# Score and transposed score banks as tiles of 1024 columns in an attention and FFN kernel

## The chip, the cores and the metric

One core of a Trainium2 chip runs the whole kernel. The metric is the device time of one execution in microseconds (us). Engines: PE (TensorE matmul), PEld (its weight load), DVE (VectorE), ACT (ScalarE), POOL (GpSimd), SP (SyncE, which issues DMAs).

## What is computed

```python
x = x + tanh(g_xattn) * attention(layernorm(x), ctx, ctx, Wq, bq, Wk, bk, Wv, bv, Wo, bo)   # 32 query heads, 8 key heads, head 32
x = x + tanh(g_ffn) * ffn(layernorm(x), gate_w, base_w, base_b, lora_A, lora_B)             # top 2 of 8 LoRA experts
# x, ctx: (8, 256, 1024) float32
# attention: scores = einsum(q, k) * scale; w = softmax(scores); y = einsum(w, v)
```

Every large product is made of three fp32r passes (high by high, high by low, low by high part).

## The kernel before

Stage A (to about 580 us) is the attention of all 8 batches, stage B the output projection and the FFN. Batches run as a first one, a `Fori` loop over the six in the middle, and a last one. A **unit** is one batch `b` and one key head `s` with its G = 4 query heads: 64 units, named here by their place s' = 0 to 7 in the batch. The loop body of step s works on three units at once: it makes the scores of the next unit `n1`, the exps of unit (b, s), and the product with V (`pv`) of the unit before, `u1`. Each engine has its own program in its own order; semaphores alone join them.

PE's order in a step: `scores(n1, 0)`, `scores(n1, 1)`, half a query projection (`q_proj`, 12 matmuls), `scores(n1, 2)`, `scores(n1, 3)`, `pv(u1)`, the other half of `q_proj`, `maxima_t(n1)`, `scores_t(s, 0)`, `scores_t(s, 1)`, a key/value piece (`kv_piece`, 12 matmuls), `scores_t(s, 2)`, `scores_t(s, 3)`. In the step s = 4 (which makes the scores of s' = 5) 8 transposes of the next batch's x (`x_transpose`, L627) stand where the first half of `q_proj` does, and in the step s = 5 (scores of s' = 6) two halves of `q_proj` stand there.

- `scores` f = 0 to 3 (L663): two matmuls of 256 columns each into PSUM bank `sc[f % 2]`. f = 2 waits until the maximum of f = 0 is taken, f = 3 until that of f = 1 is.
- `score_max` (DVE, L1111): one maximum over 128x512 per f. `maxima` (L1123, L1125) splits the eight maxima of a unit in two parts; `maxima_t` (PE) transposes them into `sc[0]`, `maxima_out` (ACT) copies them out and `maxima_in` sends them by DMA from ACT's queue into rows 96 and 97 of `Qstack`, where they are subtracted by the next product itself.
- `scores_t` f = 0 to 3 (L681): one matmul of 512 columns each into bank `tb[f % 2]`. f = 2 waits until the exp of f = 0 has read its bank, f = 3 until that of f = 1 has.
- `exps` (ACT, L916): one Exp over 128x512 per f, out of `tb` into `probT`. `add_chunks` (POOL, L542) adds two halves of `probT` per pair of heads, for the sums that `pv` makes with ones (L698).
- DVE's order in a step: four `score_max`, `maxima`, `y_out` (L1131, L1135), `q_lo` (L1082); in some steps also `x_lo` (L1103), `ln_stats` (L1094), `k_lo`, `v_evac`. In the step s = 4 two `x_lo` stand between the second and the third `score_max`.
- ACT's order: `q_hi` (L907), `maxima_out` (L925), four exps, the issue of `maxima_in`. POOL: two `add_chunks`, and in steps 0 and 1 `ctx_lo` (L533).
- SP sends queries and keys through DRAM: `queries_out`, `queries_in`, `keys_in` (L356 into `Kstack`).

Of the kernel before, what the change touches and what calls it, by code (L numbers as in the profile page):

```python
# [36 lines left out]
KV = NKV * DH  # L37
TC = T // P
# [8 lines left out]
DMA = 16  # L47


S_FILLS = 4  # L50
E_FILLS = 4
ROWS = 96
ROWS_M = ROWS + 2
X_FILLS = 4
# [3 lines left out]
AHEAD = 4  # L58
# [10 lines left out]
def unit(b, s):  # L69

    return NKV * b + s
# [12 lines left out]
def build(nc, x, ctxT, wq, wkv, wo, fwT, lbT, bq, bk, bv, bo, bb, gx, gf, out):  # L84
    ctx_ = ExitStack()
    with ctx_:
# [40 lines left out]
        negmax = sb(ctx_, "negmax", [P, 2, 2, G])  # L127
# [49 lines left out]
        def bank(name):  # L177
            return ctx_.enter_context(nc.psum_tensor(name, [P, 512], F32))

        pj = [bank("pj0"), bank("pj1")]  # L180
        sc = [bank("sc0"), bank("sc1")]
        tb = [bank("tb0"), bank("tb1")]
        kvb = bank("kvb")
        pvb = bank("pvb")

# [36 lines left out]
        s_full = sem("s_full")  # L222
        max_ok = sem("max_ok")
# [3 lines left out]
        st_full = sem("st_full")  # L227
# [270 lines left out]
        def _(pool):  # L498
# [37 lines left out]
            def add_chunks(b, s, pair):  # L536

                if pair == 0 and not (isinstance(b, int) and b == 0 and s == 0):
                    pool.wait_ge(pv_full, unit(b, s))
                pool.wait_ge(exp_ok, E_FILLS * unit(b, s) + 2 * pair + 2)  # L540
                g = slice(2 * pair, 2 * pair + 2)
                nc.gpsimd.tensor_tensor(psum_k[:, g, :], probT[:, s % 2, 0, g, :], probT[:, s % 2, 1, g, :],  # L542
                                        ALU.add).then_inc(pk_ok, 1)
# [46 lines left out]
        def _(pe):  # L590
# [57 lines left out]
                if half == 1:  # L648
                    last.then_inc(pj_full, 1)

            def scores(b, s, f, mt_wait=False):

                qc, pair = f // 2, f % 2
                if f == 0:
                    pe.wait_ge(qs_ld[s % 2], STACK * DMA * (4 * b + s // 2 + 1))
                if f == 0 and s % 4 == 0:
                    pe.wait_ge(ks_ld[s // 4], STACK * DMA * (b + 1))
                if not (isinstance(b, int) and b == 0 and s == 0 and f < 2):
                    pe.wait_ge(max_ok, S_FILLS * unit(b, s) + f - 1)
                if f == 0 and mt_wait:  # L660
                    pe.wait_ge(mt_ok, unit(b, s))
                for i in range(2):
                    last = nc.tensor.matmul(sc[f % 2][:, i * T:(i + 1) * T],  # L663
                                            Qstack[0:ROWS, s % AHEAD, 2 * pair + i, qc * P:(qc + 1) * P],
                                            Kstack[0:ROWS, s, :], start=True, stop=True)
                last.then_inc(s_full, 1)

# [3 lines left out]
                nc.tensor.transpose(sc[0][0:2 * TC * G, 0:P], mx[:, s % 2].rearrange("p h c -> p (h c)").bitcast(F32),  # L671
                                    ident[:]).then_inc(mt_full, 1)

            def scores_t(b, s, f):

                pair, kc = f // 2, f % 2
                if f == 0:
                    pe.wait_ge(m_ld[s % 2], 2 * DMA * (4 * b + s // 2 + 1))
                if not (isinstance(b, int) and b == 0 and s == 0 and f < 2):
                    pe.wait_ge(exp_ok, E_FILLS * unit(b, s) + f - 1)  # L680
                nc.tensor.matmul(tb[f % 2][:], Kstack[0:ROWS_M, s, kc * P:(kc + 1) * P],  # L681
                                 Qstack[0:ROWS_M, s % AHEAD, 2 * pair:2 * pair + 2, :].rearrange("p g t -> p (g t)"),
                                 start=True, stop=True).then_inc(st_full, 1)

            def pv(b, s):

# [52 lines left out]
                kv_piece(0, i)  # L739
            pe.wait_ge(one_ok, 3)  # L740
            scores(0, 0, 0)
            scores(0, 0, 1)
            kv_piece(0, 4)
            scores(0, 0, 2)
            scores(0, 0, 3)
            kv_piece(0, 5)
            maxima_t(0, 0)
            kv_piece(0, 6)
# [1 line left out]
            def batch(b, first, last):  # L750
                for s in range(NKV):
                    u1 = unit_before(b, s, 1, first)
                    n1 = unit_after(b, s, last)
                    if n1:
                        scores(*n1, 0, last or first and s == 0)
                        scores(*n1, 1)
                    if s < XT_STEP:
                        q_proj(b, s + AHEAD, 0)
                    elif last:
                        o_half(0, 0, (s - XT_STEP) // 2, pj, (2 * (s % 2),))  # L760
                    elif s == XT_STEP:
                        x_transpose(b + 1, 0)
                        x_transpose(b + 1, 1)
                    elif s == XT_STEP + 1:
                        q_proj(b + 1, 0, 1)
                        q_proj(b + 1, 1, 0)
                    else:
                        q_proj(b + 1, s - XT_STEP, 0)
                    if n1:
                        scores(*n1, 2)  # L770
                        scores(*n1, 3)
                    if s == XT_STEP and not last:
                        kv_piece(b + 1, s - 1)
                        x_transpose(b + 1, 2)
                        x_transpose(b + 1, 3)
                    if u1:
                        pv(*u1)
                    if last:
                        scores_t(b, s, 0)
                        scores_t(b, s, 1)  # L780
                        if s < XT_STEP:
                            q_proj(b, s + AHEAD, 1)
                        else:
                            o_half(0, 0, (s - XT_STEP) // 2, pj, (2 * (s % 2) + 1,))
                        if n1:
                            maxima_t(*n1)
                        if s == 0:
                            kv_piece(b, KV_PIECES - 1)
                        scores_t(b, s, 2)
                        scores_t(b, s, 3)  # L790
                        continue
                    if s < XT_STEP:
                        q_proj(b, s + AHEAD, 1)
                    elif s > XT_STEP:
                        q_proj(b + 1, s - XT_STEP, 1)
                    maxima_t(*n1)
                    scores_t(b, s, 0)
                    scores_t(b, s, 1)
                    if s == 0:
                        kv_piece(b, KV_PIECES - 1)  # L800
                    elif s == XT_STEP:
                        q_proj(b + 1, 0, 0)
                    else:
                        kv_piece(b + 1, s - 1)
                    scores_t(b, s, 2)
                    scores_t(b, s, 3)

            all_batches(pe, batch)

# [77 lines left out]
        def _(act):  # L887
# [19 lines left out]
                nc.scalar.activation(Qhl[:, m % AHEAD, HI, :], pj[m % 2][:, 0:T], ACT.Identity,  # L907
                                     bias=bq_sb[:, m:m + 1]).then_inc(qhi_ok, 1)

            def exps(b, s, f):  # L910

                pair, kc = f // 2, f % 2
                if f == 0 and not (isinstance(b, int) and b == 0 and s < 2):
                    act.wait_ge(pv_full, unit(b, s) - 1)
                act.wait_ge(st_full, E_FILLS * unit(b, s) + f + 1)
                nc.scalar.activation(probT[:, s % 2, kc, 2 * pair:2 * pair + 2, :].rearrange("p g t -> p (g t)"),  # L916
                                     tb[f % 2][:], ACT.Exp, scale=SCALE).then_inc(exp_ok, 1)

            def maxima_out(b, s):

# [66 lines left out]
            def batch(b, first, last):  # L987
                for s in range(NKV):
# [12 lines left out]
                            x_hi(b + 1, f)  # L1001
                    if last:
                        exps(b, s, 0)
                        exps(b, s, 1)
                    for q in q_made(b, s, last):
                        q_hi(*q)
                    if n1:
                        maxima_out(*n1)
                    if not last:
                        exps(b, s, 0)  # L1010
                        exps(b, s, 1)
                    exps(b, s, 2)
                    exps(b, s, 3)
                    if n1:
                        maxima_in(*n1)
                    if s < 2 and not last:
# [46 lines left out]
        def _(dve):  # L1063
# [40 lines left out]
                                        xnT[:, HI, 2 * f:2 * f + 2, :].rearrange("p k t -> p (k t)").bitcast(F32),  # L1104
                                        ALU.subtract).then_inc(pj_free, 1)

            def score_max(b, s, f):

                qc, pair = f // 2, f % 2
                dve.wait_ge(s_full, S_FILLS * unit(b, s) + f + 1)  # L1110
                nc.vector.tensor_reduce(negmax[:, s % 2, qc, 2 * pair:2 * pair + 2],  # L1111
                                        sc[f % 2][:].rearrange("p (g k) -> p g k", g=2), axis=AX.X, op=ALU.max,
                                        negate=True).then_inc(max_ok, 1)

            def maxima(b, s):

# [77 lines left out]
            def batch(b, first, last):  # L1194
                for s in range(NKV):
# [3 lines left out]
                        v_evac(b)  # L1199
                    if n1:  # L1200
                        score_max(*n1, 0)
                        score_max(*n1, 1)
                    if s == XT_STEP and not last:
                        x_lo(b + 1, 0)
                        x_lo(b + 1, 1)
                    if n1:
                        score_max(*n1, 2)
                        score_max(*n1, 3)
                        maxima(*n1)
                    if s in (3, 5) and not last:  # L1210
                        k_lo(b + 1, (s - 3) // 2)
# [196 lines left out]
```

## Time and profile before

| what | value |
|---|---|
| median of 3 runs | 1004.73 us (999.21 to 1004.79) |
| the profiled execution | 1004.0 us |
| its span in the trace | 1002.2 us |
| PE busy | 968.6 us |
| DVE busy | 657.9 us |
| ACT busy | 303.7 us |
| mean granted TensorE clock | 0.988 |

The span is the profiled stretch of the execution; what lies around it is 1.8 us. Matmuls overlap each other, so PE's busy time is the time in which at least one ran. A timeline row gives start, length, engine, line, operation, operands, and how many instructions of one kind it joins; in brackets how long the engine sat idle before it, and whom it waited for.

### The profile page before, as it was taken

The numbers are of one execution on the slowest core, as the hardware profiler recorded it, in microseconds if no ns is written. First come the engines' busy times: TensorE is split into PE (matmuls) and PEld (weight loads), VectorE is DVE, ScalarE is ACT, GpSimd is POOL, SyncE is SP. The second block draws the span as 40 slices with busy tenths as digits, with TensorE's granted clock in tenths as the row PEclk, the third lists the DMA queues.
The fourth block names the chain that finished last, engine by engine and source line by source line (L and its number), as shares of the span: only waits on it lengthen the run. The fifth ranks groups of instructions, "written<-read, shape, count | busy, mean of one in ns | idle before, by whom it ended". The sixth has DMA issues, their size and how long they took to land.

```text
span 1002.2 us, 19526 instructions
## 1 busy us (share of the span) xinstructions
PE 968.6 (97%) x7056; PEld 848.9 (85%) x7056; DVE 657.9 (66%) x1200; ACT 303.7 (30%) x561; POOL 242.7 (24%) x228
## 2 busy tenths in 40 slices
PE   7999999999999999999988798999999999999997
PEld 6888878888888888888876487999999999999997
DVE  4587787877877868778778786455445554444543
ACT  5344453443543534535435351110011111001100
POOL 3453443533524435235233310000000000000000
PEclk7999999999999999999999999999999999999999
DMA  9744453535435435354375631111111111111111
GB/s 303 228 144 121 155 176 107 193 97 169 158 121 189 137 113 187 95 189 157 118 216 169 234 137 64 63 63 63 63 46 54 47 63 47 57 63 63 63 43 43
DMA packets 97408, 120.70 MB, mean 120 GB/s; under 512 B 9312, under 2 KB 80096, under 8 KB 96864
## 3 DMA queue, kind: packets, MB, share of 16 engines
q1 hardware_dynamic: 95328, 119.74, 37.1%
q10 hardware_dynamic: 2048, 0.53, 0.3%
q8 instruction: 21, 0.34, 0.1%
q14 instruction: 11, 0.09, 0.0%
HBM read 81.96 MB, written 37.75 MB: 119 GB/s over the span
## 4 chain that ended last, share of the span: by engine, by line
PE 80%; DVE 9%; DMA 7%; issue 2%; SPq 1%; ACT 1%; ACTq 0%; DVEq 0%
PE sc L718 17%; PE pj L646 14%; PE pj L835 13%; PE kvb L835 6%; PE sc L663 5%; PE pvb L694 5%; PE tb L681 5%; PE kvb L611 4%; PE kvb L607 2%; DMA q_scratch<-Qhl 2%; PE pvb L698 2%; DMA Kstack<-k_scratch 2%; DVE rsum L1131 2%; PE pj L870 2%; DMA Qstack<-mT 2%
## 5 line engine op out<-in xcount | busy, mean ns | idle before, releaser
L542 POOL TENSOR_TENSOR psum_k<-probT 128x512 f32<-128x512 f32 x128 | 169.1, 1323 | 312.4 <-ACT probT L916 312.4
L1111 DVE TENSOR_REDUCE negmax<-sc 128x2 f32<-128x512 f32 x256 | 164.7, 685 | 85.0 <-PE sc L663 84.8
L646 PE MATMUL pj<-xnT,W_hi 128*128 128x256 f32 x1024 | 193.6, 289 | 0.6 <-issue 0.6
L646 PEld LDWEIGHTS pj<-xnT,W_hi 128*128 128x128 f32 x1024 | 158.9, 191 | 21.7 <-issue 20.7
L916 ACT ACTIVATE probT<-tb 128x512 f32<-128x512 f32 x256 | 137.2, 585 | 68.4 <-PE tb L681 68.4
L718 PE MATMUL sc<-W_hi,yhl 128*128 128x512 f32 x480 | 154.6, 398 | 0.0
L646 PE MATMUL pj<-xnT,W_lo 128*128 128x256 f32 x512 | 143.5, 283 | 0.2 <-DVE W_lo L1139 0.2
L835 PE MATMUL pj<-Wb_hi,x2T 128*128 128x386 f32 x512 | 134.0, 342 | 0.0
L1131 DVE RECIPROCAL rsum<-pvb 128x256 f32<-128x256 f32 x64 | 111.8, 1747 | 3.5 <-PE pvb L698 3.5
L718 PEld LDWEIGHTS sc<-W_hi,yhl 128*128 128x128 f32 x480 | 90.0, 187 | 21.7 <-issue 0.4
L646 PEld LDWEIGHTS pj<-xnT,W_lo 128*128 128x128 f32 x512 | 97.2, 191 | 0.4 <-DVE W_lo L1139 0.4
L663 PE MATMUL sc<-Kstack,Qstack 96*128 96x256 f32 x512 | 89.1, 292 | 8.1 <-DMA Kstack<-k_scratch 3.2
L718 PE MATMUL sc<-W_lo,yhl 128*128 128x512 f32 x240 | 94.8, 395 | 0.0
L663 PEld LDWEIGHTS sc<-Kstack,Qstack 96*128 96x128 f32 x512 | 74.8, 191 | 22.7 <-issue 11.3
L575 POOL TENSOR_TENSOR veps<-mv,eps 128x1 f32<-128x1 f32 x16 | 3.0, 190 | 375.6 <-DVE mv L1247 375.6
L835 PEld LDWEIGHTS pj<-Wb_hi,x2T 128*128 128x128 f32 x512 | 93.2, 188 | 0.5
L681 PE MATMUL tb<-Qstack,Kstack 98*128 98x512 f32 x256 | 87.2, 422 | 5.9 <-DMA Qstack<-mT 5.9
L907 ACT ACTIVATE Qhl<-pj,bq_sb 128x256 fp32r<-128x256 f32 x64 | 30.4, 475 | 192.7 <-PE pj L646 192.7
L835 PE MATMUL pj<-Wb_lo,x2T 128*128 128x386 f32 x256 | 84.5, 339 | 0.0
L835 PE MATMUL kvb<-Wb_hi,x2T 128*128 128x388 f32 x256 | 67.8, 340 | 2.4 <-DVE x2T L1266 1.6
L694 PE MATMUL pvb<-probT,V 128*32 128x256 f32 x1024 | 68.5, 385 | 0.0
L1171 DVE TENSOR_TENSOR x<-x,bias 128x1024 f32<-128x1024 f32 x16 | 19.6, 1225 | 63.5 <-DMA x<-x 63.4
(120 smaller groups left out, 1513.9 us busy)
## 6 DMA issues: line engine op xcount, KB each, us to landing
Qstack<-q_scratch SPq DMA_DIRECT2D x192, 128.0 KB, 2.6
q_scratch<-Qhl SPq DMA_DIRECT2D x64, 256.0 KB, 2.1
xb<-x SPq DMA_DIRECT2D x16, 512.0 KB, 5.2
ctxb_raw<-ctxT SPq DMA_DIRECT2D x16, 512.0 KB, 4.7
yT_scratch<-y_sb SPq DMA_DIRECT2D x64, 128.0 KB, 1.7
yraw<-yT_scratch SPq DMA_DIRECT2D x16, 512.0 KB, 4.8
x<-x SPq DMA_DIRECT2D x16, 512.0 KB, 3.3
out<-x SPq DMA_DIRECT2D x16, 512.0 KB, 2.6
```

The source lines that it names most:

```text
L542: nc.gpsimd.tensor_tensor(psum_k[:, g, :], probT[:, s % 2, 0, g, :], probT[:, s % 2, 1, g, :], ALU.add).then_inc(pk_ok, 1)
L611: last = nc.tensor.matmul(kvb[:, c * KV:(c + 1) * KV], ctxb[x_][:, k, c * P:(c + 1) * P], Wkv[w][:, k, KV:2 * KV], **flags)
L646: last = nc.tensor.matmul(pj[m % 2][:, 0:T], W1[w][:, k, m * P:(m + 1) * P], xnT[:, h, k, :], start=k == 0 and w == HI and h == HI, stop=k ...
L663: last = nc.tensor.matmul(sc[f % 2][:, i * T:(i + 1) * T], Qstack[0:ROWS, s % AHEAD, 2 * pair + i, qc * P:(qc + 1) * P], Kstack[0:ROWS, s, ...
L681: nc.tensor.matmul(tb[f % 2][:], Kstack[0:ROWS_M, s, kc * P:(kc + 1) * P], Qstack[0:ROWS_M, s % AHEAD, 2 * pair:2 * pair + 2, :].rearrange ...
L694: nc.tensor.matmul(pvb[DH * g:DH * (g + 1), 0:T], V[:, kc, s * DH:(s + 1) * DH], probT[:, s % 2, kc, g, :], start=kc == 0, stop=kc == TC - 1)
L718: last = nc.tensor.matmul(banks[h][:], yhl[:, c, y_, k, :], W1[w][:, k, h * 512:(h + 1) * 512], start=k == 0 and y_ == HI and w == HI, sto ...
L835: last = nc.tensor.matmul(f_bank[g][:, 0:F_AT[g + 1] - F_AT[g]], x2T[:, a, k, :], Wb[w][:, k, F_AT[g]:F_AT[g + 1]], start=k == 0 and (a, w ...
L907: nc.scalar.activation(Qhl[:, m % AHEAD, HI, :], pj[m % 2][:, 0:T], ACT.Identity, bias=bq_sb[:, m:m + 1]).then_inc(qhi_ok, 1)
L916: nc.scalar.activation(probT[:, s % 2, kc, 2 * pair:2 * pair + 2, :].rearrange("p g t -> p (g t)"), tb[f % 2][:], ACT.Exp, scale=SCALE).th ...
L1111: nc.vector.tensor_reduce(negmax[:, s % 2, qc, 2 * pair:2 * pair + 2], sc[f % 2][:].rearrange("p (g k) -> p g k", g=2), axis=AX.X, op=ALU.max,
L1131: nc.vector.reciprocal(rsum[:], pvb[:, T:2 * T]).then_inc(rs_ok, 1)
```

## The change

The two score banks become one PSUM tile `scw` of 1024 columns, and the two transposed score banks one tile `tbw`; `sc` and `tb` are now views of their halves, so that stage B is the same. `S_FILLS` and `E_FILLS` go from 4 to 2. `scores(b, s, qc)` makes all four matmuls of a query chunk behind one wait for the maximum of the chunk before, and raises one semaphore at the end; `score_max` takes one maximum over 128x1024. `scores_t(b, s, pair)` makes both matmuls of a pair behind one wait, and `exps` takes one Exp over 128x1024. The order of the matmuls on PE and what stands between them are the same.

```diff
-S_FILLS = 4
-E_FILLS = 4
+S_FILLS = 2
+E_FILLS = 2
...
-        sc = [bank("sc0"), bank("sc1")]
-        tb = [bank("tb0"), bank("tb1")]
+        scw = ctx_.enter_context(nc.psum_tensor("sc", [P, 1024], F32))
+        tbw = ctx_.enter_context(nc.psum_tensor("tb", [P, 1024], F32))
+        sc = [scw[:, 0:512], scw[:, 512:1024]]
+        tb = [tbw[:, 0:512], tbw[:, 512:1024]]
...
-                pool.wait_ge(exp_ok, E_FILLS * unit(b, s) + 2 * pair + 2)
+                pool.wait_ge(exp_ok, E_FILLS * unit(b, s) + pair + 1)
...
-            def scores(b, s, f, mt_wait=False):
+            def scores(b, s, qc, mt_wait=False):
...
-                    pe.wait_ge(max_ok, S_FILLS * unit(b, s) + f - 1)
+                    pe.wait_ge(max_ok, S_FILLS * unit(b, s) + qc)
...
-                for i in range(2):
-                    last = nc.tensor.matmul(sc[f % 2][:, i * T:(i + 1) * T],
-                                            Qstack[0:ROWS, s % AHEAD, 2 * pair + i, qc * P:(qc + 1) * P],
+                for g in range(G):
+                    last = nc.tensor.matmul(scw[:, g * T:(g + 1) * T],
+                                            Qstack[0:ROWS, s % AHEAD, g, qc * P:(qc + 1) * P],
                                             Kstack[0:ROWS, s, :], start=True, stop=True)
                 last.then_inc(s_full, 1)
...
-            def scores_t(b, s, f):
+            def scores_t(b, s, pair):
...
-                    pe.wait_ge(exp_ok, E_FILLS * unit(b, s) + f - 1)
-                nc.tensor.matmul(tb[f % 2][:], Kstack[0:ROWS_M, s, kc * P:(kc + 1) * P],
-                                 Qstack[0:ROWS_M, s % AHEAD, 2 * pair:2 * pair + 2, :].rearrange("p g t -> p (g t)"),
-                                 start=True, stop=True).then_inc(st_full, 1)
+                    pe.wait_ge(exp_ok, E_FILLS * unit(b, s) + pair)
+                for kc in range(TC):
+                    last = nc.tensor.matmul(tb[kc], Kstack[0:ROWS_M, s, kc * P:(kc + 1) * P],
+                                            Qstack[0:ROWS_M, s % AHEAD, 2 * pair:2 * pair + 2, :].rearrange("p g t -> p (g t)"),
+                                            start=True, stop=True)
+                last.then_inc(st_full, 1)
...
-            def exps(b, s, f):
+            def exps(b, s, pair):
...
-                nc.scalar.activation(probT[:, s % 2, kc, 2 * pair:2 * pair + 2, :].rearrange("p g t -> p (g t)"),
-                                     tb[f % 2][:], ACT.Exp, scale=SCALE).then_inc(exp_ok, 1)
+                nc.scalar.activation(probT[:, s % 2, :, 2 * pair:2 * pair + 2, :].rearrange("p k g t -> p k (g t)"),
+                                     tbw[:].rearrange("p (k n) -> p k n", k=TC), ACT.Exp, scale=SCALE)\
+                    .then_inc(exp_ok, 1)
...
-                nc.vector.tensor_reduce(negmax[:, s % 2, qc, 2 * pair:2 * pair + 2],
-                                        sc[f % 2][:].rearrange("p (g k) -> p g k", g=2), axis=AX.X, op=ALU.max,
-                                        negate=True).then_inc(max_ok, 1)
+                nc.vector.tensor_reduce(negmax[:, s % 2, qc, :], scw[:].rearrange("p (g k) -> p g k", g=G),
+                                        axis=AX.X, op=ALU.max, negate=True).then_inc(max_ok, 1)
```

## Rows read from the trace of the kernel before

**Rows 1.** The page: PE's busy time, and the clock over 40 slices.

```profile
PE 968.6 (97%) x7056; PEld 848.9 (85%) x7056; DVE 657.9 (66%) x1200; ACT 303.7 (30%) x561; POOL 242.7 (24%) x228
PEclk7999999999999999999999999999999999999999
```

**Rows 2.** Busy time by stretch: one batch; PE, PEld, DVE, ACT, POOL, clock, DMA.

```profile
301.00:367.00 66.00, 65.59 (x600) 56.03 (x600) 52.33 (x86) 28.83 (x58) 26.53 (x22) 1.00 0.47 148
```

**Rows 3.** Idle time (us, times) before L663, then before L1111, by releaser.

```profile
  DVE negmax L1111: 9.4, 20
...
  PE sc L663: 84.8, 86
```

**Rows 4.** Timeline, unit s' = 0 of the fifth batch: scores and their maxima.

```profile
301.66 0.41 PE L663 MATMUL sc<-Kstack,Qstack 96*128 96x256 f32 x2
302.02 0.28 PE L663 MATMUL sc<-Kstack,Qstack 96*128 96x256 f32 x1
302.11 1.29 DVE L1111 TENSOR_REDUCE negmax<-sc 128x2 f32<-128x512 f32 x2 [1.63 <-PE sc L663]
303.44 0.55 PEld L663 LDWEIGHTS sc<-Kstack,Qstack 96*128 96x128 f32 x4
```

**Rows 5.** DVE's groups by form: busy us, mean ns, idle before them.

```profile
L1111 DVE TENSOR_REDUCE negmax<-sc 128x2 f32<-128x512 f32 x256 | 164.7, 685 | 85.0 <-PE sc L663 84.8
...
L1139 DVE TENSOR_TENSOR ctxb_lo<-ctxb_raw,ctxb_hi 128x1024 fp32r<-128x1024 f32 x2 | 2.4, 1222 | 0.3 <-ACT ctxb_hi L944 0.3
L1139 DVE TENSOR_TENSOR Wkv_lo<-Wkv_raw,Wkv_hi 128x2048 fp32r<-128x2048 f32 x1 | 2.3, 2292 | 0.4 <-ACT Wkv_hi L944 0.4
```

**Rows 6.** Timeline, unit s' = 5: scores around the x transposes.

```profile
342.55 0.28 PE L663 MATMUL sc<-Kstack,Qstack 96*128 96x256 f32 x1
342.63 1.29 DVE L1111 TENSOR_REDUCE negmax<-sc 128x2 f32<-128x512 f32 x2 [1.30 <-PE sc L663]
343.44 0.19 PEld L663 LDWEIGHTS sc<-Kstack,Qstack 96*128 96x128 f32 x1
343.98 0.19 PEld L663 LDWEIGHTS sc<-Kstack,Qstack 96*128 96x128 f32 x1 [0.24 <-DVE negmax L1111]
```

**Rows 7.** Timeline, units s' = 2 to 4: late maxima and the wait for keys.

```profile
320.24 2.38 POOL L533 TENSOR_TENSOR ctxb_lo<-ctxb_raw,ctxb_hi 128x1024 fp32r<-128x1024 f32 x1 [0.33 <-ACT ctxb_hi L944]
321.15 1.51 DVE L1123 CAST mx<-negmax 128x8 fp32r<-128x8 f32 x1
326.55 2.57 DVE L1111 TENSOR_REDUCE negmax<-sc 128x2 f32<-128x512 f32 x4
327.88 0.19 PEld L663 LDWEIGHTS sc<-Kstack,Qstack 96*128 96x128 f32 x1 [0.30 <-DVE negmax L1111]
330.53 1.25 SPq L356 DMA_DIRECT2D Kstack<-k_scratch  x3
334.18 0.75 PE L663 MATMUL sc<-Kstack,Qstack 96*128 96x256 f32 x4 [0.28 <-DMA Kstack<-k_scratch]
334.85 1.28 DVE L1111 TENSOR_REDUCE negmax<-sc 128x2 f32<-128x512 f32 x2
336.08 0.30 PEld L663 LDWEIGHTS sc<-Kstack,Qstack 96*128 96x128 f32 x2
```

**Rows 8.** Timeline, scores_t and exps of a unit, and the longest pair of exps.

```profile
307.42 0.39 PE L681 MATMUL tb<-Qstack,Kstack 98*128 98x512 f32 x1
307.81 1.05 ACT L916 ACTIVATE probT<-tb 128x512 f32<-128x512 f32 x2
308.97 0.19 PEld L681 LDWEIGHTS tb<-Qstack,Kstack 98*128 98x128 f32 x1
348.71 1.09 ACT L916 ACTIVATE probT<-tb 128x512 f32<-128x512 f32 x2
```

**Rows 9.** ACT's groups by form, columns as in rows 5.

```profile
L916 ACT ACTIVATE probT<-tb 128x512 f32<-128x512 f32 x256 | 137.2, 585 | 68.4 <-PE tb L681 68.4
...
L944 ACT ACTIVATE ctxb_hi<-ctxb_raw 128x1024 fp32r<-128x1024 f32 x16 | 16.8, 1058 | 7.8 <-issue 6.9 <-DMA ctxb_raw<-ctxT 0.8
```

More of the change, by code:

```diff
@@ L649, in q_proj @@
                     last.then_inc(pj_full, 1)
-            def scores(b, s, f, mt_wait=False):
-                qc, pair = f // 2, f % 2
-                if f == 0:
+            def scores(b, s, qc, mt_wait=False):
+                if qc == 0:
                     pe.wait_ge(qs_ld[s % 2], STACK * DMA * (4 * b + s // 2 + 1))
-                if f == 0 and s % 4 == 0:
+                if qc == 0 and s % 4 == 0:
                     pe.wait_ge(ks_ld[s // 4], STACK * DMA * (b + 1))
-                if not (isinstance(b, int) and b == 0 and s == 0 and f < 2):
-                    pe.wait_ge(max_ok, S_FILLS * unit(b, s) + f - 1)
-                if f == 0 and mt_wait:
+                if not (isinstance(b, int) and b == 0 and s == 0 and qc == 0):
+                    pe.wait_ge(max_ok, S_FILLS * unit(b, s) + qc)
+                if qc == 0 and mt_wait:
                     pe.wait_ge(mt_ok, unit(b, s))
-                for i in range(2):
-                    last = nc.tensor.matmul(sc[f % 2][:, i * T:(i + 1) * T],
-                                            Qstack[0:ROWS, s % AHEAD, 2 * pair + i, qc * P:(qc + 1) * P],
+                for g in range(G):
+                    last = nc.tensor.matmul(scw[:, g * T:(g + 1) * T],
+                                            Qstack[0:ROWS, s % AHEAD, g, qc * P:(qc + 1) * P],
                                             Kstack[0:ROWS, s, :], start=True, stop=True)
@@ L672, in maxima_t @@
                                     ident[:]).then_inc(mt_full, 1)
-            def scores_t(b, s, f):
-                pair, kc = f // 2, f % 2
-                if f == 0:
+            def scores_t(b, s, pair):
+                if pair == 0:
                     pe.wait_ge(m_ld[s % 2], 2 * DMA * (4 * b + s // 2 + 1))
-                if not (isinstance(b, int) and b == 0 and s == 0 and f < 2):
-                    pe.wait_ge(exp_ok, E_FILLS * unit(b, s) + f - 1)
-                nc.tensor.matmul(tb[f % 2][:], Kstack[0:ROWS_M, s, kc * P:(kc + 1) * P],
-                                 Qstack[0:ROWS_M, s % AHEAD, 2 * pair:2 * pair + 2, :].rearrange("p g t -> p (g t)"),
-                                 start=True, stop=True).then_inc(st_full, 1)
+                if not (isinstance(b, int) and b == 0 and s == 0 and pair == 0):
+                    pe.wait_ge(exp_ok, E_FILLS * unit(b, s) + pair)
[4 more added lines that the diff above has]
+                last.then_inc(st_full, 1)
             def pv(b, s):
@@ L741, in _ @@
             scores(0, 0, 0)
+            kv_piece(0, 4)
             scores(0, 0, 1)
-            kv_piece(0, 4)
-            scores(0, 0, 2)
-            scores(0, 0, 3)
             kv_piece(0, 5)
@@ L755, in batch @@
                         scores(*n1, 0, last or first and s == 0)
-                        scores(*n1, 1)
                     if s < XT_STEP:
@@ L769, in batch @@
                     if n1:
-                        scores(*n1, 2)
-                        scores(*n1, 3)
+                        scores(*n1, 1)
                     if s == XT_STEP and not last:
@@ L779, in batch @@
                         scores_t(b, s, 0)
-                        scores_t(b, s, 1)
                         if s < XT_STEP:
@@ L788, in batch @@
                             kv_piece(b, KV_PIECES - 1)
-                        scores_t(b, s, 2)
-                        scores_t(b, s, 3)
+                        scores_t(b, s, 1)
                         continue
@@ L797, in batch @@
                     scores_t(b, s, 0)
-                    scores_t(b, s, 1)
                     if s == 0:
@@ L804, in batch @@
                         kv_piece(b + 1, s - 1)
-                    scores_t(b, s, 2)
-                    scores_t(b, s, 3)
+                    scores_t(b, s, 1)
             all_batches(pe, batch)
@@ L908, in q_hi @@
                                      bias=bq_sb[:, m:m + 1]).then_inc(qhi_ok, 1)
-            def exps(b, s, f):
-                pair, kc = f // 2, f % 2
-                if f == 0 and not (isinstance(b, int) and b == 0 and s < 2):
+            def exps(b, s, pair):
+                if pair == 0 and not (isinstance(b, int) and b == 0 and s < 2):
                     act.wait_ge(pv_full, unit(b, s) - 1)
-                act.wait_ge(st_full, E_FILLS * unit(b, s) + f + 1)
-                nc.scalar.activation(probT[:, s % 2, kc, 2 * pair:2 * pair + 2, :].rearrange("p g t -> p (g t)"),
-                                     tb[f % 2][:], ACT.Exp, scale=SCALE).then_inc(exp_ok, 1)
+                act.wait_ge(st_full, E_FILLS * unit(b, s) + pair + 1)
+                nc.scalar.activation(probT[:, s % 2, :, 2 * pair:2 * pair + 2, :].rearrange("p k g t -> p k (g t)"),
+                                     tbw[:].rearrange("p (k n) -> p k n", k=TC), ACT.Exp, scale=SCALE)\
+                    .then_inc(exp_ok, 1)
             def maxima_out(b, s):
@@ L1003, in batch @@
                         exps(b, s, 0)
-                        exps(b, s, 1)
                     for q in q_made(b, s, last):
@@ L1010, in batch @@
                         exps(b, s, 0)
-                        exps(b, s, 1)
-                    exps(b, s, 2)
-                    exps(b, s, 3)
+                    exps(b, s, 1)
                     if n1:
@@ L1105, in x_lo, with score_max @@
                                         ALU.subtract).then_inc(pj_free, 1)
-            def score_max(b, s, f):
-                qc, pair = f // 2, f % 2
-                dve.wait_ge(s_full, S_FILLS * unit(b, s) + f + 1)
-                nc.vector.tensor_reduce(negmax[:, s % 2, qc, 2 * pair:2 * pair + 2],
-                                        sc[f % 2][:].rearrange("p (g k) -> p g k", g=2), axis=AX.X, op=ALU.max,
-                                        negate=True).then_inc(max_ok, 1)
+            def score_max(b, s, qc):
+                dve.wait_ge(s_full, S_FILLS * unit(b, s) + qc + 1)
+                nc.vector.tensor_reduce(negmax[:, s % 2, qc, :], scw[:].rearrange("p (g k) -> p g k", g=G),
+                                        axis=AX.X, op=ALU.max, negate=True).then_inc(max_ok, 1)
             def maxima(b, s):
@@ L1201, in batch @@
                         score_max(*n1, 0)
-                        score_max(*n1, 1)
                     if s == XT_STEP and not last:
@@ L1206, in batch @@
                     if n1:
-                        score_max(*n1, 2)
-                        score_max(*n1, 3)
+                        score_max(*n1, 1)
                         maxima(*n1)
```

## The prediction

> **What bounds the kernel now.** I read the page first, then busy time by stretch, then who waits at the two lines that the change touches, then the timeline of one unit of each place s'. On the page PE is busy for 97% of the span, its clock full in every slice but the first [rows 1]. Over one batch of stage A it is busy 65.59 of 66.00 us, DVE 52.33, ACT 28.83 [rows 2]. So PE sets the time of stage A: a wait put into its queue is paid unless a wait that is there already swallows it, and what other engines save is worth only what PE now waits for them. That is little: PEld sat idle 9.4 us in 20 places for maxima, while DVE sat idle 84.8 us ahead of them, waiting for PE [rows 3]. DVE is late in a few units and early in the others.
>
> What the reader is to see in the timeline of one unit is how little time the two banks leave. The first two matmuls of the scores end at 302.07 and DVE begins at 302.11; its two maxima last until 303.40; PE loads the weights of the third pair at 303.44, and of the fourth two loads later, 0.24 on (the last four matmuls follow 0.12 us apart, as 301.66, 301.78, 301.90, 302.02 do) [rows 4]. So the third pair needs only the maximum of f = 0, done at about 302.79, and has 0.65 us to spare; the fourth has about 0.28.
>
> **The change, part by part.**
>
> *The price of one wide maximum.* A maximum over 512 columns takes 0.685 us; DVE passes over 1024 columns take 1.222 and over 2048 take 2.292, so 512 columns more cost 0.535 [rows 5]. One over 1024 is then 0.685 + 0.535 = 1.22 us. No row shows it from PSUM across two banks. From below it can't be under the pure streaming of 1024 columns, 2.292 - 1.222 = 1.07; from above it should not exceed the two that it replaces, 1.29 [rows 4]. I take 1.22, since the two rows that differ in width alone give it. So DVE saves only 0.07 us per pair of maxima: the second already starts while the first is ending.
>
> *What the one wait does to PE.* The maximum now begins when all four matmuls are done, at 302.02 + 0.28 = 302.30 in place of 302.07, and all four matmuls of the next chunk wait until it ends. 302.30 + 0.04 to start + 1.22 + 0.06 until PE loads (343.92 to 343.98, where a load did wait for a maximum [rows 6]) = 303.62, and PE was ready at 303.44. PE waits 0.18 us where it waited nothing. Half of `q_proj` is the cover, and it is too short by that much. Behind the waiting matmul stands all of PE's queue: the scores, `pv`, `q_proj`, `scores_t`; DVE and ACT wait for these, so the whole step moves by 0.18.
>
> By place in the batch:
> - s' = 0, 1 and 7 look like rows 4: 7, 8 and 7 units (the very first, and s' = 7 of the last batch, have slack). 22 x 0.18 = 4.0 us.
> - s' = 5: between the chunks stand 8 transposes, shorter than `q_proj`. The fourth matmul ends at 342.83, the maximum at 342.83 + 0.04 + 1.22 = 344.09, the load comes at 344.15, and that for the last two matmuls 0.24 later, at 344.39. Before, it came at 343.98, after a wait of 0.24 [rows 6]. Loss 0.41, seven times: 2.9 us.
> - s' = 2 loses 0.18 too, and at s' = 3 DVE is late. But DVE's lateness there comes from elsewhere: its small copy at 321.15 lasts 1.51 us, to the end of POOL's 2.38 us pass, and DVE starts four maxima back to back at 326.55 [rows 7]. That time doesn't move, so PE, late by 0.18, finds DVE as far on: 326.55 + 1.22 + 0.06 = 327.83, two loads later 328.07, against 327.88. The 0.19 since s' = 2 is met at s' = 4, where PE waits 0.28 us for `Kstack`, whose transfer is issued at 330.53 behind the same late DVE work [rows 7]. It is swallowed: 0.
> - s' = 4: the maxima begin at 334.85 and PE loads at 336.08 [rows 7]. DVE, whose chain there did get 0.18 later at s' = 2, begins at 335.03; + 1.22 + 0.06 = 336.31. Loss 0.23, seven times: 1.6 us.
> - s' = 6 has two halves of `q_proj` as cover: 0. In the rest of the last batch PE waits for new weights and for DVE in any case; I allow 0.3 us there, two such waits that aren't met.
>
> Sum: 4.0 + 2.9 + 1.6 + 0.3 = 8.8 us.
>
> *The exps.* `scores_t` of pair 1 waits for the whole exp of pair 0. Its second matmul ends at 307.81, and PE loads the next at 308.97 [rows 8]. The pair of exps takes 1.05 us [rows 8], ACT's pass over 1024 columns 1.058, one exp over 512 0.585 [rows 9]. A second half behind a first adds 1.05 - 0.585 = 0.465, so from below the wide one can't be under twice that, 0.93; from above it is the longest pair, 1.09 [rows 8]. I take 1.05, on which the pair and the wide pass agree: 307.81 + 0.04 + 1.05 + 0.06 = 308.96 against 308.97. It fits with 0.01 us: 0. The cover is the `kv_piece`; with 1.09 PE would wait 0.03 in some 55 units, 1.7 us. The last exp of a unit ends about 0.2 us later, as it starts behind both matmuls; `pv` is a whole half of `q_proj` and the scores away. `maxima_in` is issued from ACT's queue as the exps are handed over, so its DMAs keep their place.
>
> *Nothing else moves.* PE has the same 4 + 4 and 2 + 2 matmuls in the same order, and stage B the same instructions. Two waits and two increments fewer per unit on PE are worth 0: loads follow each other at 0.12 us across the old wait [rows 4].
>
> The Trainium skill ("Perfetto Trace Analysis", section "Optimizing Scalar/DVE Operations") says that grouping into larger operations raises throughput if the engine is saturated, and that an engine which isn't, but causes bubbles on others, may do better with its instructions broken up. By its first half the sum here would be a gain, by its second a loss; the rows put this kernel in the second, as DVE idles ahead of the maxima.
>
> Against the profiled execution's 1004.0 us (1002.2 of span, 1.8 around it) the sum gives 1004.0 + 8.8 = 1012.8 us. The median of the three runs is 1004.73, within 0.1% of it. I predict **1012.5**.
>
> **The rivals.**
>
> *Merging saves nothing (slower still).* A maximum across two banks lasts 1.29, an exp 1.09, as the pairs do. Then each of the 36 places (22 + 7 + 7) loses 0.07 more, 2.5 us, and the exps bring in their 1.7: 1012.8 + 2.5 + 1.7 = 1017. For it: nothing in the trace shows one instruction over two banks. Against it: passes on SBUF pay their fixed part once [rows 5].
>
> *The wait hardly binds (no change).* A maximum of 1.07 us, streaming alone. s' = 0, 1, 7 lose 0.03, s' = 4 0.08, s' = 5 0.27: 0.7 + 0.6 + 1.9 = 3.2, or 1007; if more of it is met by waits further on, 1004.5. For it: the wait for `Kstack` shows that delays can vanish [rows 7]. Against it: there is one such wait per batch, and PE is busy for 65.59 of 66.00 us [rows 2].
>
> *Faster.* DVE sets the pace in the late units, and each pair of maxima frees it 0.07 us earlier. The most it could give is all that PE waits for maxima, 9.4 us [rows 3]: 995. It decides if DVE is still at work when the fourth matmul ends; that holds at s' = 3 [rows 7] and in two units of the last batch only, and even there the last two matmuls go in 0.24 behind the first two instead of beside DVE's second maximum, which costs more than 0.07. The rule of larger operations that the Trainium skill gives ("Perfetto Trace Analysis", "Optimizing Scalar/DVE Operations") would come out this way.
>
> **How the numbers follow.** Forecast (1009 to 1015.5) 0.58; merging saves nothing 0.17; hardly binds 0.18; faster 0.07. The forecast's own range is a maximum of 1.15 to 1.27 us (36 places: 2.5 less to 1.8 more) and 1 us of waits met or not met further on. For 8 in 10 the range takes the second case in nearly whole and most of the third: 1004.5 to 1017.5; outside lie the fast case and the ends of two others. About 1% is what a measurement of this kernel tells from no change, so slower means above 1014: the second case and a quarter of the forecast, 0.31; faster 0.05; within 1% 0.64.
>
> **What would show it.** In the new profile: L1111 (now 128 maxima) at about 1.22 us; PE's idle time before L663 "released by negmax" up from 9.4 us to some 17 in 50 or more places, most of 0.1 to 0.2 us, and about 0.7 at s' = 5; the wait for `Kstack` smaller than 3 us or gone; hardly any wait of L681 for `probT`; the exp near 1.05; stage B of unchanged length. The forecast is wrong if the maximum is far from 1.22, if L681 waits for exps in most units, or if PE runs on through the waits.

## The result and the profile after

| | before | after |
|---|---|---|
| median of 9 runs | 1003.85 us (999.21 to 1004.79) | 1010.02 us (1007.23 to 1012.84) |
| ratio to before | | 1.0067, 95% interval 1.005 to 1.0084 |
| span of the profiled execution | 1002.2 us | 1010.7 us |
| one middle batch, from the first load of the scores of s' = 0 to the same one batch on | 66.19 us | 67.09 us |

The change costs 6.2 us by the medians. The profiled execution after is the slowest of its nine (1012.84 us), so its span shows more than the change: PE's first scores come 1.0 us later, before anything of the change, and its stage B is 1.1 us longer with the same instructions. The last five of the six middle batches are the place to look, for there each of these two kernels repeats itself within 0.15 us (the first of the six took 66.96 us before and 68.76 after, where a store of queries took 3.8 us to land and the keys came late with it).

The page of the profile after, engine times and clock, where [rows 1] stand before:

```profile
PE 974.8 (96%) x7056; PEld 850.5 (84%) x7056; DVE 643.0 (64%) x1072; ACT 300.8 (30%) x433; POOL 244.4 (24%) x228
PEclk8999999999999999999999998999999999999999
```

Busy time by stretch over the fifth batch, first the kernel before, then the one after (columns as in [rows 2]):

```profile
301.43:367.62 66.19, 65.78 (x602) 56.22 (x600) 52.33 (x86) 28.98 (x58) 26.53 (x23) 1.00 0.47 148
```

```profile
306.55:373.64 67.09, 66.44 (x602) 56.34 (x601) 50.35 (x70) 28.65 (x42) 26.55 (x23) 1.00 0.46 146
```

DVE has 2.0 us less to do in a batch and ACT 0.3, and the batch is 0.9 longer: what the wide instructions save is saved on engines that wait anyway.

The two changed lines in the groups by form (for [rows 5] and [rows 9]), and the idle time before the scores and before the maxima (for [rows 3]; PE's scores are L664 now, the maximum L1101):

```profile
L1101 DVE TENSOR_REDUCE negmax<-sc 128x4 f32<-128x1024 f32 x128 | 156.6, 1223 | 110.8 <-PE sc L664 110.8
...
L909 ACT ACTIVATE probT<-tb 128x1024 f32<-128x1024 f32 x128 | 131.3, 1026 | 80.1 <-PE tb L682 79.7
```

```profile
  DVE negmax L1101: 20.7, 35
...
  PE sc L664: 110.8, 106
```

A wide maximum takes 1.223 us, an exp 1.026. Ahead of the scores PE's loads and matmuls together sat idle 20.7 us for maxima (loads 12.7 in 20 places, matmuls 8.0 in 15, so that some waits stand in both) where it was 9.4 (7.2 and 2.2), while DVE's own waiting for PE also grew, from 84.8 to 110.8: each waits for the other in turn.

The same unit as in [rows 4], from the timeline after:

```profile
307.02 0.40 PE L664 MATMUL sc<-Kstack,Qstack 96*128 96x256 f32 x2
307.46 1.23 DVE L1101 TENSOR_REDUCE negmax<-sc 128x4 f32<-128x1024 f32 x1 [1.77 <-PE sc L664]
308.44 0.19 PEld L648 LDWEIGHTS pj<-xnT,W_lo 128*128 128x128 f32 x1
...
308.74 0.19 PEld L664 LDWEIGHTS sc<-Kstack,Qstack 96*128 96x128 f32 x1
```

The last two of four matmuls end at 307.42, the maximum runs from 307.46 to 308.69, and PE loads 0.05 later. The load before it was at 308.44 and loads follow each other 0.12 apart, so it was due at 308.56: PE waited 0.18 us. The same wait comes at s' = 0, 1, 2 and 7, and 0.26 at s' = 4; at s' = 3, where DVE is late, the load comes 0.48 late. At s' = 5, for [rows 6]:

```profile
348.33 1.22 DVE L1101 TENSOR_REDUCE negmax<-sc 128x4 f32<-128x1024 f32 x1 [1.35 <-PE sc L664]
349.60 0.19 PEld L664 LDWEIGHTS sc<-Kstack,Qstack 96*128 96x128 f32 x1 [0.68 <-DVE negmax L1101]
```

And the exps, for [rows 8]: the second transposed matmul ends at 313.10, the exp at 314.16, and PE loads at 314.24, with no wait recorded:

```profile
312.70 0.40 PE L682 MATMUL tb<-Qstack,Kstack 98*128 98x512 f32 x1
313.13 1.03 ACT L909 ACTIVATE probT<-tb 128x1024 f32<-128x1024 f32 x1
314.24 0.19 PEld L682 LDWEIGHTS tb<-Qstack,Kstack 98*128 98x128 f32 x1
```

### The profile page after: what moved, and what is told of

Read it like the earlier page. It is cut to its first block, busy times and chain, and to the rows that moved or that the text cites. A ratio compares the mean times of both kernels' runs of the same rounds, so it can differ in the third digit from the quotient of the medians.

```text
span 1010.7 us, 18976 instructions
## 1 busy us (share of the span) xinstructions
PE 974.8 (96%) x7056; PEld 850.5 (84%) x7056; DVE 643.0 (64%) x1072; ACT 300.8 (30%) x433; POOL 244.4 (24%) x228
## 4 chain that ended last, share of the span: by engine, by line
PE 83%; DVE 9%; DMA 4%; issue 1%; ACT 1%; SPq 0%; DVEq 0%; ACTq 0%
PE sc L720 17%; PE pj L648 15%; PE pj L829 13%; PE sc L664 7%; PE kvb L829 6%; PE tb L682 5%; PE pvb L696 5%; PE kvb L613 4%; DVE negmax L1101 3%; PE kvb L609 3%; PE pvb L700 2%; PE pj L864 2%; DVE rsum L1120 2%; DMA Qstack<-mT 2%; PE tb L816 1%
## 5 line engine op out<-in xcount | busy, mean ns | idle before, releaser
L1101 DVE TENSOR_REDUCE negmax<-sc 128x4 f32<-128x1024 f32 x128 | 156.6, 1223 | 110.8 <-PE sc L664 110.8
L648 PEld LDWEIGHTS pj<-xnT,W_hi 128*128 128x128 f32 x1024 | 158.5, 190 | 21.8 <-issue 20.7
L909 ACT ACTIVATE probT<-tb 128x1024 f32<-128x1024 f32 x128 | 131.3, 1026 | 80.1 <-PE tb L682 79.7
L664 PE MATMUL sc<-Kstack,Qstack 96*128 96x256 f32 x512 | 88.8, 296 | 13.1 <-DVE negmax L1101 8.0
L664 PEld LDWEIGHTS sc<-Kstack,Qstack 96*128 96x128 f32 x512 | 72.4, 189 | 31.5 <-DVE negmax L1101 12.7
```

What stands on the lines that cost most here:

```text
L648: last = nc.tensor.matmul(pj[m % 2][:, 0:T], W1[w][:, k, m * P:(m + 1) * P], xnT[:, h, k, :], start=k == 0 and w == HI and h == HI, stop=k ...
L664: last = nc.tensor.matmul(scw[:, g * T:(g + 1) * T], Qstack[0:ROWS, s % AHEAD, g, qc * P:(qc + 1) * P], Kstack[0:ROWS, s, :], start=True, ...
L909: nc.scalar.activation(probT[:, s % 2, :, 2 * pair:2 * pair + 2, :].rearrange("p k g t -> p k (g t)"), tbw[:].rearrange("p (k n) -> p k n" ...
L1101: nc.vector.tensor_reduce(negmax[:, s % 2, qc, :], scw[:].rearrange("p (g k) -> p g k", g=G), axis=AX.X, op=ALU.max, negate=True).then_inc ...
```

## The experiments

Two theories stood against each other: the loss comes from the maximum, which starts behind the fourth matmul and must end before PE goes on; or the exps, or any wait ahead of more matmuls, pay a part of it. Each run is read by its ratio to before and by its fifth batch; beside that stands the mean of the last five middle batches (from the scores of s' = 0 to those one batch on). All have several runs but one, which has a single one.

| kernel | ratio to before (95%) | fifth batch, us | less before | mean of five, us |
|---|---|---|---|---|
| before | 1 | 66.19 | | 66.26 |
| after | 1.0067 (1.005 to 1.0084) | 67.09 | +0.90 | 67.10 |
| wide exps only | 1.0018 (1.0004 to 1.0033) | 66.25 | +0.06 | 66.31 |
| wide maxima only | 1.0073 (1.0057 to 1.0089) | 67.16 | +0.97 | 67.18 |
| early half | 1.0021 (1.0006 to 1.0036) | 66.56 | +0.37 | 66.60 |
| less cover | 1.025, a single run | 68.84 | +2.65 | 68.86 |
| cover in s = 4 | 1.0039 (1.0021 to 1.0056) | 66.51 | +0.32 | 66.41 |
| cover by pv, wide | 1.0095 (1.0076 to 1.0115) | 67.77 | +1.58 | 67.66 |
| cover by pv, narrow | 1.0053 (1.0034 to 1.0071) | 67.20 | +1.01 | 67.40 |
| cover by q_proj, wide | 1.0016 (0.9998 to 1.0034) | 65.84 | -0.35 | 66.08 |
| cover by q_proj, narrow | 0.9994 (0.9976 to 1.0013) | 65.97 | -0.22 | 65.96 |

**Wide exps only.** The kernel before with `scores_t` and `exps` of the change; the diff is against the changed kernel, whose `scores` and `score_max` go back to those of before.

```diff
-S_FILLS = 2
+S_FILLS = 4
 E_FILLS = 2
...
```

> Only the exps and the transposed scores are wide; scores and maxima stay in halves. Theory (all of the loss comes from PE waiting for a maximum that starts only behind the fourth matmul): no change against before, ratio 0.999 to 1.001, one wide exp near 1.03 us, no idle time of PE ahead of the transposed scores for probT. Rival (the exps' single wait pays a part): ratio 1.002 to 1.003, with waits for probT.

The exps take 1.026 us, nothing waits for them in the middle batches, and a batch is 0.06 us longer. The ratio, 1.0018, lies between the two forecasts and doesn't decide between them; the missing waits do. Its interval, 0.04% to 0.33%, lies above no change by a hair; the middle batches account for 0.4 us of it, and where the rest is, if it is real, was not found in its trace.

**Wide maxima only.** The kernel before with `scores` and `score_max` of the change; the diff is against the kernel before.

```diff
-S_FILLS = 4
+S_FILLS = 2
 E_FILLS = 4
...
```

> Only the scores and the maxima are wide; exps stay in halves. Theory: the whole loss of the change, about 6.3 us or ratio 1.006, with PE idle ahead of the scores for negmax as in the changed kernel. Rival (the exps pay a part): 3 to 4 us, ratio 1.003 to 1.004.

The whole loss of the middle batches is here: +0.97 us per batch against +0.90 with both, and 1.0073 against 1.0067. The rival with the exps, which had 1.003 to 1.004 here, falls.

**Early half.** The changed kernel, but the maximum in two halves; PE still has one wait ahead of all four matmuls.

```diff
+                    if g % 2 == 1:
+                        last.then_inc(s_full, 1)
...
+                for h in range(2):
+                    dve.wait_ge(s_full, S_FILLS * unit(b, s) + 2 * qc + h + 1)
+                    nc.vector.tensor_reduce(negmax[:, s % 2, qc, 2 * h:2 * h + 2], sc[h]...
```

> The changed kernel with wide banks and one wait for both halves, but the maximum is taken in two halves of 512 columns, the first of which starts behind the second matmul. Theory (the late start is what costs): the two maxima end 1.29 us after a start that is 0.24 earlier, so PE waits 0.02 us in place of 0.18 at an ordinary place, 0.24 at s' = 5 and 0.1 at s' = 4: about 3 us less what the wait for keys swallows, ratio 1.001 to 1.003. Rival (one wait ahead of all four matmuls is what costs, however the maximum is taken): ratio 1.006 as in the changed kernel.

The timeline of its unit s' = 0, and then of s' = 5:

```profile
302.27 0.64 PE L664 MATMUL sc<-Kstack,Qstack 96*128 96x256 f32 x4
302.71 1.29 DVE L1103 TENSOR_REDUCE negmax<-sc 128x2 f32<-128x512 f32 x2 [1.62 <-PE sc L664]
304.05 0.31 PEld L664 LDWEIGHTS sc<-Kstack,Qstack 96*128 96x128 f32 x2
...
343.38 1.29 DVE L1103 TENSOR_REDUCE negmax<-sc 128x2 f32<-128x512 f32 x2 [1.29 <-PE sc L664]
344.73 0.42 PEld L664 LDWEIGHTS sc<-Kstack,Qstack 96*128 96x128 f32 x3 [0.51 <-DVE negmax L1103]
```

The matmuls run from 302.27 to 302.91, but the first half starts at 302.71, both are done at 304.00, and PE loads at 304.05, as good as in time. Of the places that were in time before, s' = 5 alone, with its short cover, waits: 0.51. At s' = 3, where DVE is late in the kernel before too, PE's load waits as well. Two narrow maxima, 0.07 us more work for DVE, are better for PE than one wide one that starts 0.24 later: 0.53 of the 0.90 us per batch go. What is left, 0.37, is the one wait ahead of four matmuls where DVE is late or the cover short: mostly s' = 5, whose step is 0.25 us longer than before, as two more loads now stand behind the wait.

**Less cover.** The changed kernel with the query projection split 9 + 15 in place of 12 + 12 matmuls.

```diff
+                cut = HK if m == 0 else HK - 1
-                order = [... for k in range(half * HK, (half + 1) * HK) ...]
+                order = [... for k in range(*((0, cut), (cut, KC))[half]) ...]
```

> The changed kernel with the query projection split 9 + 15 matmuls (but for m = 0): 0.36 us less of work between the two score groups at s' = 0, 1, 2, 3, 4 and 7, all else the same. Theory (PE waits for the maximum exactly by what the cover lacks): the wait at each of these six places grows by 0.36, a batch by 6 x 0.36 = 2.1 us to about 69.2. Rival (the wait is a fixed price of one wait ahead of four matmuls): a batch stays within 0.5 us of 67.1.

The timeline of its unit s' = 0, and the idle time of its loads and matmuls ahead of the scores:

```profile
311.98 0.40 PE L665 MATMUL sc<-Kstack,Qstack 96*128 96x256 f32 x2
312.42 1.23 DVE L1102 TENSOR_REDUCE negmax<-sc 128x4 f32<-128x1024 f32 x1 [1.95 <-PE sc L665]
313.70 0.19 PEld L665 LDWEIGHTS sc<-Kstack,Qstack 96*128 96x128 f32 x1 [0.46 <-DVE negmax L1102]
```

```profile
  DVE negmax L1102: 50.0, 110
```

From the fourth matmul's end (312.38) to PE's load it is the same 1.32 us as in the changed kernel (307.42 to 308.74), so the wait grows by what the cover lost. A batch is 1.75 us longer than in the changed kernel, where 6 x 0.36 = 2.1 was expected: 0.34 to 0.36 more in each of the steps of s' = 0, 1, 2 and 7, 0.54 more at s' = 4, but 0.19 less at s' = 3, where DVE is late in the changed kernel anyway (its wait grows by 0.04 only) and the wait for the keys behind it gets shorter. The rival, within 0.5 us of 67.1, falls.

**Cover in s = 4.** The changed kernel with `kv_piece` ahead of the second score group in the step s = 4.

```diff
+                    if s == XT_STEP and not last:
+                        kv_piece(b + 1, s - 1)
                     if n1:
                         scores(*n1, 1)
                     if s == XT_STEP and not last:
-                        kv_piece(b + 1, s - 1)
                         x_transpose(b + 1, 2)
```

> The changed kernel with one move: in the step s = 4 the 12 matmuls of kv_piece go ahead of the second four score matmuls, so that 1.4 us more of work stand between them and the first four. Theory: the wait of 0.7 us at s' = 5 goes, seven times 0.7 = 5.0 us off the changed kernel, or 1 to 1.5 us above before, ratio 1.001 to 1.002. Rival (the wait comes back at the transposes, which need the x parts that DVE makes behind the maxima): no gain, ratio 1.006.

In the fifth batch the step from the scores of s' = 5 to those of s' = 6 takes 8.15 us, where it took 8.85 in the changed kernel and 8.44 before: the 0.7 that was expected, and the rival falls. By the mean of five batches 0.69 us go; the fifth itself is only 0.58 shorter, as its keys landed later. The ratio 1.0039 missed the expected 1.001 to 1.002 and is higher than seven such batches give (7 x 0.15 = 1.1 us by the mean). Its last batch with the way to stage B took 97.96 us where before took 93.79, with a lower granted clock; first the kernel before, then this one:

```profile
500.11:593.90 93.79, 81.35 (x598) 61.35 (x596) 73.78 (x93) 42.96 (x64) 30.86 (x22) 0.95 0.63 205
```

```profile
500.29:598.25 97.96, 83.87 (x598) 62.73 (x596) 71.01 (x77) 42.29 (x45) 31.97 (x22) 0.91 0.61 196
```

That stretch has PE's longest waits in both, and the instructions in it are those of the changed kernel, which took 93.42 us. PE is busy 2.5 us longer (81.35 to 83.87), which a clock of 0.91 in place of 0.95 can account for (an estimate: 4% of 81 us is 3.3); it is also idle 1.7 us longer, which is not explained, and whether the other runs of this kernel met the same was not seen. So why the ratio is above 1.002 stays open.

**Cover by pv, wide and narrow.** The second score group goes behind the value products of `pv`, ahead of its sums, and in the step s = 4 behind `kv_piece`; once on the changed kernel, once on the kernel before. In the diff, part 0 of `pv` is its value products and part 1 its sums; the narrow one has `scores(*n1, 2)` and `scores(*n1, 3)` in place of `scores(*n1, 1)`.

```diff
...
                     if u1:
-                        pv(*u1)
+                        pv(*u1, 0)
+                    if n1 and s != XT_STEP:
+                        scores(*n1, 1)
+                    if u1:
+                        pv(*u1, 1)
...
```

> The changed kernel with more work between the two score groups in every step: the second four score matmuls go behind the value products of pv (ahead of its sums with ones), and in the step s = 4 behind kv_piece. Theory: all of PE's waits for the maxima in the middle batches go; a batch takes the 66.26 us of before less the 0.3 us that before itself waited at s' = 5, so 65.9 to 66.0 against 67.1 in the changed kernel; ratio to before 0.996 to 0.999. Rival (the later second maximum is missed by the transposed maxima): PE waits in front of the transpose of the maxima instead, a batch of 66.5 or more, ratio 1.002 or more.

> The kernel before, its four banks and four maxima and exps kept, with the same move as in the run with covers everywhere. Theory: with cover enough the width of the maximum is worth nothing to PE, so a batch takes the same 65.9 to 66.0 us as with wide tiles and covers, ratio to before 0.996 to 0.999, and the two agree within 0.1 us per batch. Rival (the wide maximum frees DVE, which helps once PE no longer waits): this one is slower than the wide one by 0.2 us or more per batch.

Both missed: 1.0095 wide, and 1.0053 (1.0034 to 1.0071) narrow. The waits for the maxima did go (in the middle batches of the wide one PE waits for `Kstack` alone), but PE became busier itself: 67.47 us in the fifth batch, 66.44 in the changed kernel. Its loads in the wide one around the moved scores:

```profile
308.41 0.54 PEld L664 LDWEIGHTS sc<-Kstack,Qstack 96*128 96x128 f32 x4 [0.41 <-issue]
309.08 0.16 PEld L706 LDWEIGHTS pvb<-psum_k,ones 128*32 128x32 f32 x8
309.65 0.30 PEld L648 LDWEIGHTS pj<-xnT,W_hi 128*128 128x128 f32 x2 [0.41 <-issue]
```

And before, where `pv` is whole:

```profile
304.12 0.59 PEld L694 LDWEIGHTS pvb<-probT,V 128*32 128x32 f32 x16
304.80 0.35 PEld L698 LDWEIGHTS pvb<-psum_k,ones 128*32 128x32 f32 x8
305.56 0.30 PEld L646 LDWEIGHTS pj<-xnT,W_hi 128*128 128x128 f32 x2 [0.41 <-issue]
```

Each time PE goes from `pv`'s matmuls with 32 weight columns back to those with 128, the next load comes 0.41 us late; cut in two, `pv` pays that twice. Both pay it: step by step the wide and the narrow one agree within 0.05 us in the middle batches, but for the step from s' = 3 to s' = 4, which ends when the keys land. Over the whole kernel the wide one is still slower, by 4.0 us between the medians, where seven middle batches give 7 x 0.26 = 1.8; the rest is open.

**Cover by q_proj, wide and narrow.** The move of s = 4, and the query projection split 15 + 9, so that 0.36 us more of the same kind of matmul stand between the score groups.

```diff
...
+                cut = HK if m == 0 else HK + 1
...
```

> The changed kernel with kv_piece ahead of the second score group in the step s = 4, and with the query projection split 15 + 9 matmuls in place of 12 + 12 (but for m = 0), so that 0.36 us more of work of the same tile shape stand between the two score groups. Theory (too little cover by 0.18 us, and what the cover by pv cost was the switch between matmuls of 128 and of 32 columns): all waits for the maxima in the middle batches go and no new cost comes; a batch takes 65.6 to 66.0 us (before 66.26, changed kernel 67.1), ratio to before 0.994 to 0.999. Rival (any move of the scores costs): 66.5 us or more per batch.

> The kernel before, four banks and four maxima and exps, with the same two moves as the run with 15 + 9 matmuls. Theory: the width is worth nothing once the cover is enough; a batch takes the same 65.6 to 66.0 us, within 0.1 us of the wide one; ratio 0.994 to 0.999. Rival (wide instructions free DVE and ACT, which then counts): the wide one is faster by 0.2 us or more per batch.

Now no wait for maxima is recorded in the middle batches, and nothing new comes; by the starts of the loads the wide one has 0.22 us left at s' = 3, ahead of the wait for the keys. PE's waits from 300 to 366 us, in the wide one:

```profile
PE sc L665 <- DMA Kstack<-k_scratch: 0.4, 1, 0.4
```

The fifth batch takes 65.84 us wide and 65.97 narrow, and the mean of the last five middle batches, from load to load at s' = 0, is 66.08 wide and 65.96 narrow, against 66.26 before: with cover enough, the width makes no difference to the steps of the middle batches (they agree within 0.01 us, but for the one that ends when the keys land), though DVE has 50.04 us of work in the wide one and 51.61 in the narrow. Over the whole kernel neither is told from before (1.0016 and 0.9994, intervals that hold 1); the expected 0.994 to 0.999 was missed by the wide one and barely by the narrow one. The wide one is again slower over the whole kernel, by 2.0 us between the medians, and the intervals overlap; what the width costs outside the middle batches stays open. No version here beats the kernel before beyond its interval.

## Why the prediction came out as it did

The sign, the mechanism and the size of one wait were right; the sum was 8.8 us and the measured difference of the medians is 6.2, as one term was mis-sized: what the wait for the keys at s' = 4 swallows. That the profiled execution took 1012.84 us, next to the sum's 1012.8, is luck: 2.1 us of it lie ahead of the first scores and in stage B, and about 1 us in the first middle batch.

By the starts of PE's loads, as means over the last five middle batches, the steps from the scores of s' = 0, 1, ... 7 to the next unit's changed by +0.16, +0.16, +0.08, -0.32, +0.20, +0.40, 0 and +0.16 us: 0.84 together. Forecast were +0.18, +0.18, +0.18, -0.18, +0.23, +0.41, 0 and +0.18, which is 1.18. Point by point:

- *The wide maximum*: 1.22 forecast, 1.223 measured. It pays its fixed part once across two banks, so "merging saves nothing" falls, and so does the bound of 1.07.
- *The single wait*: 0.18 us forecast for an ordinary place, 0.18 seen; the early half and the 9 + 15 split show that it is what the cover lacks of the 1.32 us from the fourth matmul's end to the load, neither the width nor the wait as such.
- *s' = 5*: 0.41 forecast. The step got 0.40 longer, and the cover in s = 4 gave 0.70 back, which is that loss and the 0.3 that the kernel before lost there already.
- *s' = 2 to 4, the step that failed*: I had the delay of 0.19 us since s' = 2 met by PE's wait for `Kstack` at s' = 4, counted that as 0, and charged the 0.36 us of s' = 0 and 1 in full. In fact that wait took up nearly all that PE had lost since s' = 0. It was longer than the 0.28 that I read from the matmul's row: the load's own row has 0.71 us of idle time before the change,

```profile
334.18 0.54 PEld L663 LDWEIGHTS sc<-Kstack,Qstack 96*128 96x128 f32 x4 [0.71 <-issue]
```

and 0.32 after it:

```profile
335.68 1.25 SPq L358 DMA_DIRECT2D Kstack<-k_scratch  x3
...
339.41 0.30 PEld L664 LDWEIGHTS sc<-Kstack,Qstack 96*128 96x128 f32 x2 [0.32 <-issue]
```

Neither row names the keys, but by the landing times in the trace this load starts 0.11 to 0.12 us after the last key transfer has landed, in each of the last five middle batches of both kernels (and of the others here, but for one batch). So PE's time at s' = 4 is that of the keys. Their transfer is issued 5.15 us later than in [rows 7] (330.53 to 335.68), PE loads 5.23 later (334.18 to 339.41), while PE at s' = 0 of this batch was 5.12 later. So from s' = 0 to s' = 4 PE lost only 0.11 us, though it waited 0.17 to 0.18 at each of s' = 0, 1 and 2. By my terms it would have lost 0.36 (s' = 0 and 1). PE's delay at s' = 2 was about 5.47, so the transfer for the keys came 0.3 us earlier against PE than I had it: SP issued the queries' load ahead of it 2.03 us after their store (332.12 to 334.15), and 2.34 after it before (326.66 to 329.00); it is so in all five batches, 2.04 against 2.32 to 2.35. Why that store landed sooner was not tried.
- *s' = 4*: 0.23 forecast; PE was 5.46 later at s' = 5 (341.96 to 347.42) than before, 0.23 more than at s' = 4 (0.20 by the mean of five batches).
- A batch thus cost 0.84 to 0.90 us in place of the 3 x 0.18 + 0.41 + 0.23 = 1.18 of the forecast; seven times the difference, 0.28 to 0.34, is 2.0 to 2.4 us, which is most of the 2.6 that the sum had too much.
- *The exps*: 0 forecast with 0.01 us to spare; 0.06 us per batch with the exps alone. The exp came out at 1.026, not 1.05.
- *PE's idle time for maxima*: some 17 us in 50 or more places was forecast, 20.7 in 35 came. Both sums, and the 9.4 that I gave to the loads alone, hold loads and matmuls, so the real waits are shorter than they say; and waits of 0.1 to 0.2 us mostly hide in the overlap of loads and matmuls and are not listed.
- *Faster* fell: DVE's work fell by 2 us per batch and nothing of it reached PE in the middle batches, even with cover enough. The sentence of the Trainium skill ("Perfetto Trace Analysis", "Optimizing Scalar/DVE Operations") that instructions broken up may let work complete sooner, where an engine isn't saturated but causes bubbles on another, is borne out here by the early half: 66.56 us against 67.09.

## What to carry to other kernels

Two half buffers are not only two instructions: the first half's consumer starts while the second half is made. Before merging them, take the distance from the producer's last instruction to the point where the buffer is needed again, and set it against the merged consumer's whole length and the two hand-overs; if the producer is the bound and the distance is shorter, each use costs the difference. It costs nothing where a later wait takes it up, if what is waited for doesn't get later too, as the keys here. More work of the same shape between the two uses takes the cost away, and in the middle batches the width then hardly matters.

## What the runs showed of the hardware that was not expected

- Matmuls of 32 and of 128 weight columns don't mix for free: going back to 128 columns, the next weight load came 0.41 us or more late at all 64 places of the kernel before (0.41 at 61 of them). Steps with `pv` cut in two take 0.27 to 0.36 us longer than with the cover by `q_proj`, wide against wide and narrow against narrow; the step of s' = 5, whose `pv` isn't cut, takes 8.14 to 8.15 us in all four, and that of s' = 3 is left out, as it ends when the keys land. The Trainium skill ("TensorEngine Tiling (Array Packing)", section "Tiling Modes") says that a change of the tiling mode drains TensorE; the late loads agree. No run here changed the mode alone.
- Stage B, the same instructions in all kernels, took 408.30 us in the profile before, 409.42 after and 406.75 in the one with the cover in s = 4. Differences of that size between two single profiles say nothing of a change; the repeated middle batches do.
